# Moving feed-forward products to the head of an attention round, and normalisations to ScalarE

## The diff under test

- Gate and up products of the first two hidden parts (f = 0, 1) move from the second half of the round to its head and use the two score banks p_s instead of p_a1 and p_a0; the third part stays, with its hidden product after the last value product.
- The layer norms' last step, (x - mean) * rstd, goes from VectorE to ScalarE as `Identity(x * rstd + below)`; VectorE computes below = -mean * rstd. This holds for the normalisation of block b+2 (xn) and the two of block b-2 (rows, xnr).
- The statistics of block b+2 are taken before the value products 4 to 15 instead of after the division, the transposes of x are issued before the output projection, and GpSimd's small powers move in its list.

```diff
--- before.py
+++ after.py
...
@@ -510,6 +514,7 @@
 
         def root(b):
             pool.wait_ge(ln_var.sem, ln_var.at(b))
+            pool.wait_ge(ln_done.sem, ln_done.at(b - 1))
             nc.gpsimd.tensor_tensor(rstd[:], ve[:], half[:, 0:TT], ALU.pow).then_inc(ln_rstd.sem, 1)
 
         def first_rest(b):
...
@@ -559,21 +564,21 @@
             root(1)
             root(2)
             for b in range(1, B + 1):
-                if 1 <= b - 2:
-                    second_root(b - 2)
                 if b == 1:
                     add_bias(1)
                 if b < B:
                     add_bias(b + 1)
+                if 1 <= b - 2:
+                    second_root(b - 2)
                 if b == B:
                     residual(b - 2)
                     send(0, range(0, 6))
+                if b + 2 <= B:
+                    root(b + 2)
                 first_rest(b)
                 if 1 <= b - 2 and b < B:
                     residual(b - 2)
                 third_part(b)
-                if b + 2 <= B:
-                    root(b + 2)
                 if b == B:
                     send(0, range(6, GT))
             layer1["steps"](1, 0, 0)
@@ -591,7 +596,26 @@
         return main, tail
 
     def scalar(act):
-        start(act, [xt_copied, lat_copied, v_copied, sc_copied, exp_done, part1, part2, gated, xt2_copied, ht2_copied, eg_done])
+        start(act, [ln_done, pre_done, xt_copied, lat_copied, v_copied, sc_copied, exp_done, part1, part2, gated, xt2_copied, ht2_copied, eg_done])
+        def normalize(b):
+            act.wait_ge(ln_shift.sem, ln_shift.at(b))
+            act.wait_ge(xt_full.sem, xt_full.at(b - 1))
+            for t in range(TT):
+                ins = nc.scalar.activation(xn[:, t], x[:, -b % NX, t], ACT.Identity, bias=below[:, t:t + 1], scale=rstd[:, t:t + 1])
+            ins.then_inc(ln_done.sem, 1)
+
+        def pre_normalize(b):
+            act.wait_ge(pre_shift.sem, pre_shift.at(b, 2))
+            for t in range(TT):
+                ins = nc.scalar.activation(rows[:, TT * (b - 1) + t, 0:D], x1[:, b % 2, t], ACT.Identity, bias=below2[:, 0, t:t + 1],
+                                           scale=root2[:, 0, t:t + 1])
+            ins.then_inc(pre_done.sem, 1)
+            act.wait_ge(pre_shift.sem, pre_shift.at(b))
+            act.wait_ge(pre_full.sem, pre_full.at(b - 1, 2))
+            for t in range(TT):
+                ins = nc.scalar.activation(xnr[:, t], x1[:, b % 2, t], ACT.Identity, bias=below2[:, 1, t:t + 1], scale=rr[:, t:t + 1])
+            ins.then_inc(pre_done.sem, 1)
+
         def copy_xt(b):
             act.wait_ge(xt_full.sem, xt_full.at(b))
             nc.scalar.activation(xt[:, b % NT], p_a0[:], ACT.Copy).then_inc(xt_copied.sem, 1)
...
-            nc.scalar.activation(hid[:, f], p_a1[:], ACT.Silu, scale=1.0 / 127.0).then_inc(gated.sem, 1)
+            nc.scalar.activation(hid[:, f], p_s[:, 0] if f < 2 else p_a1[:], ACT.Silu, scale=1.0 / 127.0).then_inc(gated.sem, 1)
 
         def copy_xt2(b):
             act.wait_ge(pre_full.sem, pre_full.at(b, 1))
...
@@ -662,9 +688,13 @@
                     layer1["convolved"](1, 0)
                     layer1["convolved"](1, 1)
                     layer1["silu_u"](1, 0)
+                if old:
+                    gate(b - 1, 0)
+                    gate(b - 1, 1)
                 if after:
                     layer1["convolved"](2, 0)
                 if pre:
+                    pre_normalize(b - 2)
                     copy_xt2(b - 2)
                 if new:
                     copy_scores(b, 0)
@@ -693,19 +723,15 @@
                     act.wait_ge(w_loaded, 16 * (len(layer1_loads) + 1))
                     nc.scalar.activation(a_neg[:], w["a_log"][:], ACT.Exp).then_inc(begin["begun"], 1)
                 if old:
-                    gate(b - 1, 0)
+                    gate(b - 1, 2)
                 if after:
                     layer1["gated"](2, 0)
                 if last:
                     layer1["dt_in"](1, 0)
                 if new:
                     second_part(b)
-                if old:
-                    gate(b - 1, 1)
                 if after:
                     layer1["gated"](2, 1)
-                if old:
-                    gate(b - 1, 2)
                 if last:
                     layer1["dt_in"](1, 1)
                     layer1["silu_z"](1, 0)
...
+                    normalize(b + 2)
                     copy_xt(b + 2)
                     copy_latent(b + 2)
 
         def tail(k):
+            if k == 2:
+                pre_normalize(B)
             if k == 4:
                 copy_xt2(B)
             if k == 5:
...
@@ -744,12 +773,10 @@
             dve.wait_ge(ln_stats.sem, ln_stats.at(b, 2))
             nc.vector.tensor_scalar(ve[:], mv[:, :, 1], EPS, None, ALU.add).then_inc(ln_var.sem, 1)
 
-        def normalize(b):
+        def shift_mean(b):
             dve.wait_ge(ln_rstd.sem, ln_rstd.at(b))
-            dve.wait_ge(xt_full.sem, xt_full.at(b - 1))
-            for t in range(TT):
-                ins = nc.vector.tensor_scalar(xn[:, t], x[:, -b % NX, t], mv[:, t, 0:1], rstd[:, t:t + 1], ALU.subtract, ALU.mult)
-            ins.then_inc(ln_done.sem, 1)
+            dve.wait_ge(ln_done.sem, ln_done.at(b - 1))
+            nc.vector.scalar_tensor_tensor(below[:], mv[:, :, 0], -1.0, rstd[:], ALU.mult, ALU.mult).then_inc(ln_shift.sem, 1)
 
         def rope_q(b):
             dve.wait_ge(q_full.sem, q_full.at(b, 1))
...
-            nc.vector.scalar_tensor_tensor(hid[:, f], p_a0[:], 1.0 / 127.0 ** 2, hid[:, f],
+            nc.vector.scalar_tensor_tensor(hid[:, f], p_s[:, 1] if f < 2 else p_a0[:], 1.0 / 127.0 ** 2, hid[:, f],
                                            ALU.mult, ALU.mult).then_inc(hidden_done.sem, 1)
 
         def divide(b):
@@ -851,18 +878,13 @@
             dve.wait_ge(pre_stats.sem, pre_stats.at(b, 5))
             nc.vector.tensor_scalar(var2[:, 1], rr[:], EPS, None, ALU.add).then_inc(pre_stats.sem, 1)
 
-        def pre_normalize(b):
+        def pre_means(b):
             dve.wait_ge(pre_root.sem, pre_root.at(b))
-            nc.vector.tensor_tensor(rr[:], root2[:, 0], root2[:, 1], ALU.mult).then_inc(pre_done.sem, 1)
-            for t in range(TT):
-                ins = nc.vector.tensor_scalar(rows[:, TT * (b - 1) + t, 0:D], x1[:, b % 2, t], mv2[:, t, 0:1], root2[:, 0, t:t + 1],
-                                              ALU.subtract, ALU.mult)
-            ins.then_inc(pre_done.sem, 1)
-            dve.wait_ge(pre_done.sem, pre_done.at(b, 1))
-            dve.wait_ge(pre_full.sem, pre_full.at(b - 1, 2))
-            for t in range(TT):
-                ins = nc.vector.tensor_scalar(xnr[:, t], x1[:, b % 2, t], mv2[:, t, 0:1], rr[:, t:t + 1], ALU.subtract, ALU.mult)
-            ins.then_inc(pre_done.sem, 1)
+            nc.vector.tensor_tensor(rr[:], root2[:, 0], root2[:, 1], ALU.mult).then_inc(pre_shift.sem, 1)
+            dve.wait_ge(pre_done.sem, pre_done.at(b - 1))
+            nc.vector.scalar_tensor_tensor(below2[:, 0], mv2[:, :, 0], -1.0, root2[:, 0], ALU.mult, ALU.mult).then_inc(pre_shift.sem, 1)
+            dve.wait_ge(pre_shift.sem, pre_shift.at(b, 1))
+            nc.vector.scalar_tensor_tensor(below2[:, 1], mv2[:, :, 0], -1.0, rr[:], ALU.mult, ALU.mult).then_inc(pre_shift.sem, 1)
 
         def choose(grp):
 
...
@@ -956,17 +978,21 @@
             nc.vector.tensor_copy(spread[:].rearrange("r i c -> r (i c)"), spread_f).then_inc(setup, 1)
             rope_q(1)
             rope_k(1)
-            normalize(2)
+            shift_mean(2)
             for b in range(1, B + 2):
                 new, old, pre, after = b <= B, 1 < b, b > 2, b == B + 1
                 if new:
                     score_products(b, 0)
+                if old:
+                    hidden(b - 1, 0)
                 if pre:
                     pre_statistics(b - 2)
                 if new:
                     score_products(b, 1)
+                if old:
+                    hidden(b - 1, 1)
                 if pre:
-                    pre_normalize(b - 2)
+                    pre_means(b - 2)
                 if after:
                     layer1["second_rest"](1, 0)
                 if b == 5:
@@ -995,20 +1021,21 @@
                     maximum(b, 1)
                     less_maximum(b, 0)
                     less_maximum(b, 1)
+                if b + 2 <= B:
+                    statistics(b + 2)
                 if old:
                     for n in range(4, H):
                         value_products(b - 1, n)
-                        if n in (8, 11, 14):
-                            hidden(b - 1, (n - 8) // 3)
+                        if n == 9 and b + 2 <= B:
+                            shift_mean(b + 2)
                         if after and n == 7:
                             layer1["third_part"](1, 1)
+                    hidden(b - 1, 2)
                     divide(b - 1)
-                if b + 2 <= B:
```

(66 more changed lines are left out.)

## What the kernel has to compute

```python
x = L0_attn_x                                   # (8, 512, 128)
xn = _layernorm(x)
x = x + L0_attn(xn, ...) + L0_ffn(xn, ...)
xn = _layernorm(x)
x = x + L1_attn(xn, ...) + L1_ffn(xn, ...)      # state-space mixer, mixture of experts

def L0_attn(x):        # 16 heads of 8; attention runs over the heads of each token
    q = rope(x @ Wq + bq)
    k, v = split((x @ Wdown + bdown) @ Wup + bup);  k = rope(k)
    att = softmax(einsum('bthd,btgd->bthg', q, k) / sqrt(8))
    return einsum('bthg,btgd->bthd', att, v) @ Wout + bout

def L0_ffn(x):         # hidden width 384, integer weights times 1/127
    return (silu(x @ wg) * (x @ wu)) @ wd
```

## Where the time went without the edit

| | before |
|---|---|
| median of 3 runs | 1139.42 us (1135.68 to 1141.71) |
| profiled execution: time, span | 1140.65 us, 1138.9 us |
| PE busy | 834.1 us (73%) |
| DVE busy | 940.7 us (83%) |
| ACT busy | 528.1 us (46%) |
| POOL busy | 605.2 us (53%) |
| mean granted TensorE clock | 0.84 of full |

### One profiled run, no edit

One profiled execution on the slowest core, in us unless ns is written; L12 is line 12 of the kernel. 1 busy time (PEld: TensorE's weight loads), 2 busy tenths in 40 slices (PEclk: granted clock), 3 DMA queues, 4 the chain that ended last, 5 costly groups with the idle time before them and its releaser, 6 DMA issues. The chain is left out here.

```text
span 1138.9 us, 12206 instructions
## 1 busy us (share of the span) xinstructions
PE 834.1 (73%) x3584; PEld 391.6 (34%) x3584; DVE 940.7 (83%) x1254; ACT 528.1 (46%) x792; POOL 605.2 (53%) x357
## 2 busy tenths in 40 slices
PE   3658778688787876587886888787787787754645
PEld 1113333233333323234543544444445444311111
DVE  2557878868787755689999999999899999999997
ACT  0012123131222343257687588685785786753330
POOL 1021122111212356237677777559777887679995
PEclk9569798987989787769999999898998998865665
DMA  4887557566653028451873772855855667536511
GB/s 124 220 182 170 160 143 182 155 156 175 151 133 99 15 82 212 139 145 42 230 207 86 189 219 80 208 141 131 221 155 136 175 162 161 129 69 128 111 19 33
DMA packets 85023, 161.48 MB, mean 142 GB/s; under 512 B 12603, under 2 KB 54748, under 8 KB 76636
## 3 DMA queue, kind: packets, MB, share of 16 engines
q1 hardware_dynamic: 73692, 152.26, 52.1%
q0 software_dynamic: 11264, 8.43, 4.3%
HBM read 116.26 MB, written 31.80 MB: 130 GB/s over the span
## 5 line engine op out<-in xcount | busy, mean ns | idle before, releaser
L1696 POOL TENSOR_TENSOR hs<-hs,c_rep 128x1024 f32<-128x1024 f32 x123 | 309.3, 2514 | 131.3 <-DVE hs L1951 130.9
L2065 PE MATMUL p_s_du<-block_in,spread 96*128 96x512 bf16 x256 | 112.5, 442 | 165.4 <-DVE hs L1951 165.0
L1943 DVE TENSOR_TENSOR p_s_du<-p_s_du,b_rep 128x512 f32<-128x512 f32 x256 | 174.0, 680 | 4.2 <-PE p_s_du L2065 4.0
L1951 DVE TENSOR_TENSOR_SCAN hs<-slots,p_s_du 128x512 f32<-128x512 f32 x108 | 131.8, 1220 | 11.1 <-DVE p_s_du L1943 0.5
L803 DVE TENSOR_TENSOR value_prod<-p_eb_y_acc,v 128x512 f32<-128x512 f32 x128 | 83.7, 683 | 51.3 <-PE p_eb_y_acc L1110 49.5
L2065 PEld LDWEIGHTS p_s_du<-block_in,spread 96*128 96x128 bf16 x256 | 25.8, 101 | 270.4 <-DVE hs L1951 241.5
L1951 DVE TENSOR_TENSOR_SCAN hs<-steps,p_s_du 128x512 f32<-128x512 f32 x88 | 107.4, 1220 | 9.1 <-issue 0.4
L1730 POOL DMA_INDIRECT y_xr<-moe_sums,position x64 | 106.3, 1661 | 11.5 <-issue 8.2
L517 POOL TENSOR_TENSOR sc<-ex,ex_part 128x1024 f32<-128x1024 f32 x8 | 17.0, 2128 | 172.8 <-ACT ex_part L623 172.8
L2079 PE MATMUL p_eb_y_acc<-hs,gather 128*32 128x512 f32 x512 | 82.8, 724 | 9.1 <-POOL hs L1696 4.2
L779 DVE TENSOR_TENSOR score_prod<-qb,p_k_misc 128x2048 f32<-128x2048 f32 x32 | 72.3, 2281 | 12.4 <-issue 6.7
(11 more groups left out here) (198 smaller groups left out, 1765.0 us busy)
## 6 DMA issues: line engine op xcount, KB each, us to landing
qb<-rq_rows SPq DMA_DIRECT2D x32, 1024.0 KB, 13.6
steps<-dt_rows SPq DMA_DIRECT2D x22, 1024.0 KB, 7.7
wm<-in_wmoe SPq DMA_DIRECT2D x46, 384.0 KB, 4.6
slots<-dt_rows SPq DMA_DIRECT2D x10, 1024.0 KB, 7.8
moe_rows<-zeros SPq DMA_DIRECT2D x8, 774.0 KB, 6.3
stack<-ex_part SPq DMA_DIRECT2D x96, 64.0 KB
block_in<-y_part SPq DMA_DIRECT2D x192, 32.0 KB
xg<-moe_rows SPq DMA_DIRECT2D x22, 258.0 KB, 4.4
```

The lines of the kernel that those rows point to most:

```text
L1696: nc.gpsimd.tensor_tensor(hs[:, n:n + 2], hs[:, n:n + 2], c, ALU.mult)\
L1943: nc.vector.tensor_tensor(p_du[:, k % 2], p_du[:, k % 2], b_rep[p][:, order[k][3]], ALU.mult).then_inc(dbu_done.sem, 1)
L1951: nc.vector.tensor_tensor_scan(hs[:, n % NA], decay_of(b, k), p_du[:, k % 2], 0.0, ALU.mult, ALU.add).then_inc(scanned.sem, 1)
L2065: nc.tensor.matmul(p_du[:, k % 2], spread[:, i], block_in[:, (2 * b + s) % NB, j], start=True, stop=True).then_inc(du_full.sem, 1)
```

## Expected

VectorE was taken to set the pace in the first layer's steady rounds, TensorE close behind. Work removed and waits closed, less 2 to 3 us given back, net about 3 us in six or seven rounds, about 20 us: 1119 us, range 1105 to 1138.

## On the chip

The kernel now needs 3.5% less time.

| | before | after |
|---|---|---|
| median | 1140.57 us (1135.68 to 1142.24, 4 runs) | 1099.92 us (1098.04 to 1100.98, 4 runs) |
| ratio to before, 95% interval | | 0.9649 (0.9615 to 0.9682) |
| span of the profiled execution | 1138.9 us | 1096.2 us |
| PE, DVE, ACT busy | 834.1, 940.7, 528.1 us | 817.5, 920.6, 569.8 us |
| mean granted TensorE clock | 0.840 | 0.857 |

The kernel became 3.5% faster, which is more than the range on record (1105 to 1138 us) allows. Executions of one kernel scatter (25 of the kernel before, on another occasion, took 1127.05 to 1143.95 us), so a difference of a few us between two single traces can be chance.

The account below looks back on a forecast made before the run.

Parts of the forecast that it names:

- That VectorE sets the pace and waits in the second half for TensorE and ScalarE, and that the move would close most of these waits: First layer's steady rounds, second half: VectorE's waits of 1.67 us for TensorE and 1.50 us for ScalarE's gate mostly close.
- 2 to 3 us a round given back at the head in new waits of the hidden products: Head of the round: products around the score sums and sums waiting for ScalarE's gates cost 2 to 3 us a round.
- The feared stall: Slower case: at the head the second hidden product stalls VectorE some 6 us; 1147 us; slower by over 0.5%: chance 0.11.
- 2.6 us of VectorE's work a round: Steady round: normalisations of 1.01 and twice about 1.10 us leave VectorE, some 0.5 us of small shifts returns.
- About 3 us in each of six or seven rounds, 20 us in all: First layer: net gain of about 3 us a round, about 20 us in all; second layer's work unchanged.
- the missing give-back: The 2 to 3 us a round allowed at the head for new waits of the hidden products.
- The lower clock at the head as the danger: Slower case: TensorE runs the whole head at the lower clock, rounds grow about 1 us each, 1147 us; chance slower 0.11.

## Afterwards

### Why the prediction failed in size and held in kind

The forecast was faster, by about 20 us to 1119 us, with a range down to 1105 us. The kernel went from 1140.6 to 1099.9 us, ratio 0.9649. **The main cause is the move of two gate and two up products out of the second half of the round: with these alone put back, and the rest of the change kept, the kernel took 1132.9 us, ratio 0.9967 (0.9921 to 1.0012), so nine tenths of the gain hang on it** (0.0318 of 0.0351; by the interval, over three quarters). It pays in full only with the early transposes and ScalarE's normalisations: with the order alone put back the ratio is 0.9848, with the normalisations alone on VectorE, at a place free of GpSimd, 0.9807. The three losses of 3.2, 2.0 and 1.6% add up to almost twice the gain, so none of the parts has a share of its own, and no run has the move alone in the kernel before. By what way the move pays is shown only in part: shorter waits of VectorE, many of which stood behind a TensorE at its lower clock (last point below).

- *That VectorE sets the pace and waits in the second half for TensorE and ScalarE, and that the move would close most of these waits:* right in the main. In rounds 3 to 7 of the first layer's nine VectorE waited 29.2 us for TensorE before its value products, 7.6 us for ScalarE before hidden products and 5.9 us before the division; after, 15.3, 0 and 2.9 us. The first sum also holds waits in the first half of the round (up to 3.7 us at a time), which the forecast didn't count.
- *2 to 3 us a round given back at the head in new waits of the hidden products:* this step failed. They waited 1.3 us in five rounds, 0.3 us a round. Without the term the forecast's own sum would have been 5 to 6 us a round, and 6.0 us was measured; that this fits so well is partly luck, as the points below show. The changed order puts the transposes before the output projection, so the latent, the gate and the up product follow without a gap while VectorE still adds up the block and forms its first score product; the up product starts at 247.97 us and the hidden product that needs it follows the score product at 249.03 us without a wait. The feared stall is real where this fails: with the late order put back these waits came to 28.4 us in rounds 3 to 7, up to 6.2 us at a time. In round 2 of the changed kernel, where the transposes follow a pause of 3.94 us and the gate product took 2.08 us, it is there as well (5.68 and 2.59 us), and that round is 5.2 us longer than before (48.38 against 43.20 us).
- *2.6 us of VectorE's work a round* (its terms, 3.2 less 0.5 us, give 2.7)*:* too high for this kernel. Busy time fell by 9.6 us in five rounds, 1.9 us a round, because the small shift of 128x4 elements takes up to 2.05 us where it falls beside GpSimd's operation on 128x1024 elements, and 0.15 to 0.16 us elsewhere. In the kernel with the products put back the shift meets no such operation, and there the work fell by 3.2 us a round. No run has the shift at another place in the changed kernel.
- *About 3 us in each of six or seven rounds, 20 us in all:* mis-sized as a whole. Rounds 3 to 7 gave 6.0 us each, 30.2 us together, by the missing give-back and the waits. Rounds 8 and 9 gave another 12.3 us, twice what the same 3 us a round would put there. In round 8 the second layer's first steps stand between the gates: before, TensorE waited 2.25 us for ScalarE, whose gate stood behind two steps of the second layer, the next products ran at the lower clock (1.2 of 2.4 GHz; 2.08 and 1.95 us for 1.02), and a value product waited 4.43 us; after, the longest such wait in that half is 2.52 us. With the products put back rounds 8 and 9 took 104.49 us; with only the order or only the normalisations put back 93.21 and 94.99 us, so most of this gain belongs to the move. Not all 12.3 us need be gain: in the kernel with useless products in TensorE's earlier gaps, whose rounds 8 and 9 have the code of the kernel before, they took 102.36 us, and the wait of 4.43 us was one of 2.74 us.

Round 8 of the kernel before: TensorE's third gate and third up product, and VectorE's value product behind them:

```profile
403.51 2.08 PE L1134 MATMUL p_a_gu<-xt,wg 128*128 128x512 f32 x2 [2.25 <-ACT hid L633]
...
407.81 1.95 PE L1141 MATMUL p_a_gu<-xt,wu 128*128 128x512 f32 x2
```

```profile
411.17 0.69 DVE L803 TENSOR_TENSOR value_prod<-p_eb_y_acc,v 128x512 f32<-128x512 f32 x1 [4.43 <-PE p_eb_y_acc L1110]
```

- *The lower clock at the head as the danger:* it came the other way; the mean granted clock of rounds 3 to 7 rose from 0.87 to 0.94. A faster head alone is not the cause: filling TensorE's gaps in the kernel before with useless products brought 0.92 in those rounds of its profiled execution, and the ratio 1.0028 (0.9984 to 1.0071). The Trainium skill's page "TensorE: Matmul & The Clock Gate" (Part 1) says that the engine's activity releases the throttle, and the head agrees (2.08 us a query pair behind gaps, 1.13 us with them filled). The later drop in the kernel with the gaps filled, with TensorE idle for 1.03 and 0.27 us before it, is not explained by any row here, and later drops are dear. With the products put back, rounds 3 to 7 took 21.2 us longer than in the changed kernel, 20.6 us of it in the three rounds at 0.82 to 0.84; the two rounds at 0.92 took 43.2 and 43.3 us for 44.7 and 41.3 us (at 0.89 and 0.96). In one of the slow three TensorE was busy for 14.8 us without a break at 0.50 of full speed, the lower level, and VectorE waited 4.79 us for a value product behind it; in the next round that wait was 0.29 us. In both, TensorE had stood idle for 2.18 us at the head, where the changed kernel, with the moved products in that place, has 0.78 us there and 1.18 us further on. All ten executions with the products put back have a lower mean clock (0.832 to 0.842) than the four of the changed kernel (0.857 to 0.867). So a large part of the move's 3.2% probably comes by way of TensorE's clock; how large, and why one round drops for long and the next doesn't, stays open, since no run has the products back at a held clock.

### What to carry to other kernels

Where two engines hand work to and fro in short steps, look for steps that need nothing of that exchange and put them where the other engine is busy with long operations; then make sure that what they need is ready there, or the wait only moves. Undo the parts of such a change one at a time before giving each a share: here each alone undone costs 1.6 to 3.2% of a gain of 3.5%. Compare the granted clock round by round before a wait is put down to the order of the work. And relieving the engine that sets the pace brings less than the work saved as long as it then waits: with the products put back VectorE worked 16 us less in five rounds than before, and the rounds became only 9 us shorter.

### What the runs showed of the hardware

GpSimd held some of VectorE's instructions up far beyond their own times. With the normalisations put back on VectorE, four of them, 128x128 elements each, took 5.65 us beside three GpSimd operations, and 1.10 us two value products sooner; that place alone was worth 2.2% of the kernel, about 25 us (ratios 1.0030 and 0.9807). GpSimd's three took no longer than without them (2.12, 1.18 and 2.12 us; 2.13, 1.19 and 2.14 us in the run with the sooner place). The shift of 128x4 elements took 2.04 us beside a GpSimd operation of 2.12 us. Not every VectorE instruction is held: the four value products behind that shift, which read one operand from PSUM, took 2.47 us beside GpSimd's next two operations, and 2.47 us in the kernel before with GpSimd idle. The Trainium skill's page "SBUF — State Buffer" ("SBUF: two separate sides") calls the port pair that the two share an exclusive lock, held for a whole instruction, where VectorE's instruction is in a two-port mode or has two SBUF inputs. The traces agree in that the first normalisation ended at 310.24 us, just behind GpSimd's first operation (310.16 us), and the last at 313.78 us, behind GpSimd's last (313.45 us); which mode VectorE ran in, no row shows. ScalarE pays more for the same four normalisations, 1.64 us against VectorE's 1.01 us, but in a steady round it has the time (busy 16.4 of 41 to 45 us).
